# Reordering the third layer, the starts of the expert loops and the output projection in a four-layer kernel

## The diff under test

1. **Attention (`mha_block`).** The projection of a window is cut into its two token tiles: tile 0 in step 7 as before, tile 1 in step 0 of the next window, before `turn_x`. DVE's add moves from step 7 to the next step 0, behind its maxima and ahead of the moments.
2. **Expert loops (`moe_block`).** SP loads three experts up front and ACT none at expert 0. Of the pads only SP's first and ACT's second stand before the loop; ACT writes pad e+2 at the head of expert e (at the end of a pass those of the next); POOL writes none. PE reads one bound before the loop and the bound of expert e+1 at the head of expert e; the filler is one run of 18 calls, 24 with GLU and 28 in a second pass, where it was 8 (16 in a second pass). POOL adds `beta` to five windows before it waits for the bounds of the first pass, and to three at the head of the second. PE waits for `summed` in a second pass. POOL's priming stores read constants, not `X`.
3. **Third layer (`l2`).** POOL: `normalize(w+2)` before `z_root_of(w+3)`. ACT: `squared_relu` before `squares`. DVE: `gate_rows` before `f_normalize`, the last two `weigh` before both statistics, those of z behind the first `mix`. PE: the two fills around `spread(w, 1)` go, but for the last window; two of four `values` stand behind `turn_f`; `turn_x` before `turn_m`.

The diff, with context cut:

```diff
--- before.py
+++ after.py
@@ -460,6 +460,7 @@
             if s == 0 and b >= 2:
+                add(b - 2)
                 vector.wait_ge(added, b - 1)
@@ -474,8 +475,6 @@
                     encode(b - 1, 1)
-            if s == 7 and 0 < b < B - 1:
-                add(b - 1)
         top(4 * B - 1)
@@ -611,15 +610,15 @@
 
-        def project_out(b):
+        def project_out(b, i):
             pe.wait_ge(encT_ready, b + 1)
...
             after(pe, rt.logits_read, b)
-            for i in range(TPB):
-                for c in range(DC):
-                    ins = pe.matmul(ps_q[:, i * D:(i + 1) * D], encT[:, c, i * P:(i + 1) * P], w[:, 3, c, :],
-                                    start=c == 0, stop=c == DC - 1)
-            ins.then_inc(out_done, 1)
+            for c in range(DC):
+                ins = pe.matmul(ps_q[:, i * D:(i + 1) * D], encT[:, c, i * P:(i + 1) * P], w[:, 3, c, :],
+                                start=c == 0, stop=c == DC - 1)
+            if i == TPB - 1:
+                ins.then_inc(out_done, 1)
 
@@ -659,6 +658,8 @@
                 values((u - 5) // 2)
+            if s == 0 and b >= 2:
+                project_out(b - 2, 1)
             if s == 0 and b + 1 < B:
@@ -679,10 +680,11 @@
             if s == 7 and 0 < b < B - 1:
-                project_out(b - 1)
+                project_out(b - 1, 0)
         scores(LAST)
         turn_maxima(4 * B - 1)
-        project_out(B - 2)
+        project_out(B - 2, 0)
+        project_out(B - 2, 1)
         scores(LAST + 1)
@@ -695,7 +697,8 @@
         keep_busy(pe, G, ps_s[0], 1)
-        project_out(B - 1)
+        project_out(B - 1, 0)
+        project_out(B - 1, 1)
 
@@ -1038,7 +1041,7 @@
 
-        for n in range(WB - 1):
+        for n in range(WB):
             load(sync, n)
@@ -1075,30 +1078,32 @@
 
+    def add_beta(pool, b):
+        x = X[:, TPB * b:TPB * (b + 1), :]
+        pool.tensor_tensor(x, x, beta[:, :].unsqueeze(1).to_broadcast([P, TPB, D]), ALU.add)
+
     def gpsimd_program(pool):
...
                 at_row = 2 * TOKENS + (3 + 3 * p + i) * R
-                pool.dma_start(G.yout[at_row:at_row + R, :], X[:, 0, :]).then_inc(at.stored[k], 16)
+                pool.dma_start(G.yout[at_row:at_row + R, :], G.consts[:, 0:D]).then_inc(at.stored[k], 16)
         rt.root(pool, B - 1)
...
 
-        pool.wait_ge(rt.ends_ready, 1)
-        rt.pad(pool, 0, pads[0], range(5, E))
+        if BOOST:
+            pool.wait_ge(affine_landed, 16)
+            for b in range(B // 2 + 1):
+                add_beta(pool, b)
         pool.wait_ge(rt.bounds_ready, 1)
-        if BOOST:
-            rt.pad(pool, 1, pads[1], range(E))
         for p, at in enumerate(passes):
+            if p:
+                for b in range(B // 2 + 1, B):
+                    add_beta(pool, b)
             away, width = (G.rows[1], ROW) if BOOST and p == 0 else (G.yout, D)
...
                 pool.wait_ge(laid, 16 * B)
-            if p:
-                pool.wait_ge(affine_landed, 16)
-                for b in range(B):
-                    x = X[:, TPB * b:TPB * (b + 1), :]
-                    pool.tensor_tensor(x, x, beta[:, :].unsqueeze(1).to_broadcast([P, TPB, D]), ALU.add)
             with pool.Fori(0, (count + 1) >> 1) as j:
@@ -1121,7 +1126,7 @@
         act.wait_ge(rt.ends_ready, 1)
-        rt.pad(act, 0, pads[0], range(1, 5))
+        rt.pad(act, 0, pads[0], (1,))
         if leaving:
@@ -1137,10 +1142,14 @@
                 n = E * p + e
-                if n + WB - 1 < E * len(passes):
+                if e + 2 < E:
+                    rt.pad(act, p, pads[p], (e + 2,))
+                elif p + 1 < len(passes):
+                    rt.pad(act, p + 1, pads[p + 1], (e + 2 - E,))
+                if n and n + WB - 1 < E * len(passes):
                     if e:
                         act.wait_ge(at.y_done, PRIMED + lo)
-                    elif p:
+                    else:
                         act.wait_ge(passes[0].y_done, PRIMED + count)
@@ -1313,10 +1322,8 @@
             prime(pe, at.xT_done, at.h_done, at.y_done)
-            ends = []
-            for e in range(E):
-                ends.append(end_of(pe, p, e))
-                keep_busy(pe, G, PS[7], 1)
+            ends = [end_of(pe, p, 0)]
+            keep_busy(pe, G, PS[7], 28 if p else 24 if GLU else 18)
 
@@ -1325,14 +1332,14 @@
 
-            if p:
-                keep_busy(pe, G, PS[7], 8)
             transposes(0)
...
                 pe.wait_ge(weights_landed[q], 16 * (UP + 1) * (n // WB + 1))
+                if e + 1 < E:
+                    ends.append(end_of(pe, p, e + 1))
                 with pe.Fori(lo, hi) as j:
@@ -1344,7 +1351,7 @@
                     transposes(j + 1)
-                    pe.wait_ge(at.y_ready, PRIMED + j)
+                    pe.wait_ge(at.summed if p else at.y_ready, PRIMED + j)
                     for i, half in enumerate(HALVES):
@@ -1979,11 +1986,10 @@
                     f_root(w_ - LAG)
-                if w_ + 3 < B:
-                    z_root_of(w_ + 3)
                 if w_ + 2 < B:
...
                 if w_ + 3 < B:
+                    z_root_of(w_ + 3)
                     z_add(w_ + 3)
@@ -2080,10 +2086,11 @@
                     act.preload_act_table_set("sigmoid_and_others")
+                if w_ >= LAG:
+                    squared_relu(w_ - LAG)
                 if now:
...
                 if w_ >= LAG:
-                    squared_relu(w_ - LAG)
                     receptance(w_ - LAG)
@@ -2297,20 +2304,21 @@
                     weigh(w_, 1)
+                if more:
+                    gate_rows(w_ + 1)
                 if w_ >= LAG:
...
                 if more:
-                    gate_rows(w_ + 1)
                     gates_in(w_ + 1)
-                if w_ + 2 < B:
-                    mean_and_var(w_ + 2)
-                if w_ + 3 < B:
-                    z_mean_and_var(w_ + 3)
                 if now:
...
                     weigh(w_, 3)
+                if w_ + 2 < B:
+                    mean_and_var(w_ + 2)
                 if w_ >= LAG:
                     mix(w_ - LAG, 1, k_mixed)
+                if w_ + 3 < B:
+                    z_mean_and_var(w_ + 3)
                 if more:
@@ -2508,22 +2516,23 @@
                     spread(w_, 1)
-                if now and w_:
+                if w_ == B - 1:
                     fill(w_, 1)
...
                     qk(w_, 1)
-                    values(w_, 0)
-                    values(w_, 1)
                 if w_ == B:
...
                     keep_busy(pe, G, ps_o[0], 5)
+                if now:
+                    values(w_, 0)
+                    values(w_, 1)
                 if w_ == 0:
-                    fill(w_, 2)
+                    fill(w_, 1)
                 if now:
@@ -2543,10 +2552,10 @@
                     fill(w_, 4)
+                if w_ + 2 < B:
+                    turn_x(w_ + 2)
                 if more:
                     turn_m(w_ + 1)
-                if w_ + 2 < B:
-                    turn_x(w_ + 2)
```

## What the kernel has to compute

```python
x = x + L0_xattn(layernorm(x), ctx, mask)   # 4 query heads of 64, one key/value head
x = x + L0_ffn(layernorm(x))                # 8 experts, top 2, relu, weighted
x = x + L1_xattn(layernorm(x), ctx, ctx)    # 16 heads of 16, projections with biases
x = x + L1_ffn(layernorm(x))                # below
x = x + L2_xattn(layernorm(x), ctx, ctx)    # mLSTM: gates, q k^T * exp(decay) , per-head layernorm
x = x + L2_ffn(layernorm(x))                # RWKV mix: r * (square(relu(k)) @ W_v.T)
x = x + L3_xattn(layernorm(x), ctx, ctx)    # 16 heads of 16
x = x + L3_ffn(layernorm(x))                # 8 experts, top 2, a * silu(b) @ W_out
# L1_ffn(x): expert of choice 1 on x, then expert of choice 2 on x + 0.5 * (its output),
# both summed with the gates' weights; returns layernorm(x + sum) * gamma + beta
# L2_ffn: step = x_prev - x along the tokens; x_r, x_k = mixtures of x and x_prev by mu_r, mu_k
```

## The kernel as it stood

| what | value |
|---|---|
| median of 3 runs | 1415.19 us (1411.68 to 1415.5) |
| profiled execution | 1412.58 us |
| its span | 1410.6 us |
| mean granted clock of TensorE | 0.962 |
| PE busy | 1255.1 us (89%), 9884 instructions |
| PE's weight loads | 1003.2 us (71%) |
| DVE, ACT, POOL busy | 851.2 (60%), 472.5 (33%), 472.2 (33%) |
| costliest PE groups | up projection L1342 264.6, down projection L1351 199.3, scores L559 150.0 |
| keep_busy L150 | 100.7 us in 348 records |

### One profiled run, no edit

One profiled execution on the slowest core, in us unless ns is written; L12 is line 12 of the kernel. 1 busy time (PEld: TensorE's weight loads), 2 busy tenths in 40 slices (PEclk: granted clock), 3 DMA queues, 4 the chain that ended last, 5 costly groups with the idle time before them and its releaser, 6 DMA issues. The chain is left out here.

```text
span 1410.6 us, 31497 instructions
## 1 busy us (share of the span) xinstructions
PE 1255.1 (89%) x9884; PEld 1003.2 (71%) x9884; DVE 851.2 (60%) x2809; ACT 472.5 (33%) x1119; POOL 472.2 (33%) x452
## 2 busy tenths in 40 slices
PE   4999789997899998799898899898899998799995
PEld 3777589995566665598787666776566665599994
DVE  6788444445677776344575477664566776366663
ACT  3556111112556554011111244443555554011110
POOL 1244612223224434422322256532134343222231
PEclk9999899998999999899999999999999999899998
DMA  9001334322101301564554100000001111645523
GB/s 309 36 24 40 113 112 137 126 65 75 46 24 39 133 33 54 198 196 140 169 180 144 47 14 1 1 1 23 8 24 40 33 44 46 226 94 138 138 48 86
DMA packets 86180, 120.07 MB, mean 85 GB/s; under 512 B 11248, under 2 KB 63600, under 8 KB 85776
## 3 DMA queue, kind: packets, MB, share of 16 engines
q1 hardware_dynamic: 45984, 51.53, 12.0%
q10 hardware_dynamic: 25856, 35.14, 7.8%
q0 software_dynamic: 14224, 31.92, 7.8%
HBM read 82.53 MB, written 38.13 MB: 86 GB/s over the span
## 5 line engine op out<-in xcount | busy, mean ns | idle before, releaser
L1342 PEld LDWEIGHTS bank<-f_xT,f_up 128*128 128x128 f32 x2144 | 263.2, 197 | 8.8 <-DVE f_xT L1216 3.7
L1342 PE MATMUL bank<-f_xT,f_up 128*128 128x128 f32 x2144 | 264.6, 280 | 2.1 <-DVE f_xT L1216 2.1
L415 DVE TENSOR_REDUCE mha_nmax<-bank 128x2 f32<-128x512 f32 x256 | 170.1, 686 | 112.4 <-PE bank L559 85.6
L1351 PE MATMUL bank<-f_down,f_hT 128*128 128x256 f32 x832 | 199.3, 382 | 1.7 <-DVE f_z L1289 1.4
L308 ACT ACTIVATE l_took<-bank 128x512 f32<-128x512 f32 x256 | 138.9, 598 | 143.6 <-PE bank L567 143.6
L559 PE MATMUL bank<-l_took,mha_q 32*128 32x256 f32 x1024 | 150.0, 411 | 40.6 <-DVE mha_nmax L415 28.9
L1351 PEld LDWEIGHTS bank<-f_down,f_hT 128*128 128x128 f32 x832 | 150.6, 191 | 21.0 <-DVE f_z L1289 2.3
L1109 POOL DMA_INDIRECT yout<-f_y,f_to x66 | 81.3, 1232 | 245.3 <-DVE f_y L1293 108.1
L559 PEld LDWEIGHTS bank<-l_took,mha_q 32*128 32x128 f32 x1024 | 91.4, 190 | 81.0 <-DVE mha_nmax L415 54.5
L567 PE MATMUL bank<-l_took 32*128 32x256 f32 x1024 | 145.5, 406 | 0.7 <-ACT l_took L308 0.7
L1156 ACT ACTIVATE f_hT<-bank,f_b 128x128 f32<-128x128 f32 x148 | 46.2, 363 | 280.9 <-PE bank L1342 280.9
(11 more groups left out here) (294 smaller groups left out, 2268.0 us busy)
## 6 DMA issues: line engine op xcount, KB each, us to landing
f_up<-in_W ACTq DMA_DIRECT2D x26, 512.0 KB, 4.8
l_took<-rows SPq DMA_DIRECT2D x91, 132.0 KB
f_down<-in_W ACTq DMA_DIRECT2D x20, 512.0 KB, 5.7
l_took<-rows SPq DMA_DIRECT2D x21, 264.0 KB, 2.7
ring<-yout SPq DMA_DIRECT2D x8, 512.0 KB, 4.1
mha_ctxT<-in_ctxT SPq DMA_DIRECT2D x16, 256.0 KB, 2.8
f_up<-in_W SPq DMA_DIRECT2D x6, 512.0 KB, 5.7
f_up<-in_V ACTq DMA_DIRECT2D x6, 512.0 KB, 4.4
```

Source lines behind the costliest of these rows:

```text
L415: vector.tensor_reduce(nmax[:, p, :, at], ps_s[n % 2][:, :].rearrange("p (k s) -> p k s", s=S), AX.X, ALU.min).then_inc(max_ready, 1)
L1342: ins = pe.matmul(into, up[q][i][:, c, m * P:(m + 1) * P], xT[:, c, :], start=c == 0, stop=c == DC - 1)
L1351: ins = pe.matmul(ps_y[:, 0:D], hT[:, m, :], down[q][:, m, :], start=m == 0, stop=m == HC - 1)
```

## Expected

PE was taken as the bound, so edits pay where it waits: attention scores, expert starts, the third layer's loop. −6.0 −16.8 +2.1 +3.0 = −17.7 from 1412.58 gives 1394.9, a median of about 1396; range 1386 to 1408.

## Timing with the edit

New time over old: 0.9885, so faster.

The changed kernel takes 1397.88 us in the median (1395.36 to 1400.19, 4 runs), the kernel before 1414.02 beside it (1411.68 to 1415.5). The ratio is 0.9885, with a 95% interval of 0.9864 to 0.9905: 16 us faster. The forecast was 1396 in a range of 1386 to 1408. The profiled execution took 1400.19 us, 2.3 over its own median.

The account below looks back on a forecast made before the run.

Parts of the forecast that it names:

- Attention, −6.0 forecast: Second and fourth layer: splitting the projection lets scores start earlier, −3.0 us a layer; bounds 0 and −8.
- 0.63: Attention: gain in us per window from PE's own work, in 5 windows a layer, less about 0.15 for the last two.
- Starts, −16.8 forecast: Expert passes start earlier and warm: layer 0 −5.4, layer 1 −6.4 and −2.9, layer 3 −2.1 us.
- +0.9: Layer 3's expert start: filler ends at 1225.0, so the up projection starts 0.9 us later, but warm.
- layer 0's (−2.4): Layer 0's first expert tile: warm up projection 1.8 us less, transposes and down projection 0.3 to 0.6 less.
- The reason I gave for x: Expert starts: x is fetched late beside pads and weights; without most pads it is in place near 177 in layer 0.
- The early load of these weights, which I counted at 0: Expert starts: SP loading a third expert before the loop instead of ACT a little later changes nothing, 0 us.
- x stays late because three experts are asked for first: Rival at expert starts: weights, not pads, slow x's fetch; 3.0 and 2 us lost, total about 1402; chance 0.13.
- the 0.3 us that I gave for it: Layer 1's first copy of x on DVE: by the lock rule it would wait for POOL's beta adds, 0.3 us or so.
- Register loads, +2.1 forecast: PE's loads at expert boundaries: 0.1 us each for 21 boundaries, 0 in the last pass; bounds 0 and 18.2.
- Third layer, +3.0 forecast: POOL's normalize ahead of z's root lengthens windows 2 to 4 by 1.0 us each; windows 5 and 6 gain; bounds −12, +12.
- the shift that I forecast: Third layer: z's two products on POOL come at 869.6 and 870.9 instead of 868.62 and 869.96, shifting DVE's lock by 1.0.

Follow-up runs that it names:

- short_fill: Changed kernel with the filler back at its old number of calls (8 in a first pass, 16 in a second), as one run; 1400.69 us.
- loads_front: Changed kernel with PE reading all eight bounds of a pass ahead of the filler, none at the experts' boundaries; 1422.78 us.
- pads_early: Changed kernel with the third layer's new order only in windows 5 and 6, and POOL's and ACT's early pads put back ahead of the loops; 1396.44 us.
- weights_late: Changed kernel with the third layer's new order only in windows 5 and 6, and ACT loading the third expert at expert 0 again; 1397.57 us.
- att_only: Kernel before the change with only the attention projection cut into halves; 1409.41 us, ratio 0.9980.
- pool_undone: Changed kernel with z's root before normalize again on POOL in the third layer; 1402.74 us.
- pool_and_fill: Changed kernel with z's root before normalize again on POOL and one filler call back on PE in windows 1 to 7; 1410.5 us.
- fill_back: Changed kernel with one filler call (0.7 us) back on PE before turn_z in windows 1 to 7 of the third layer; 1401.07 us.
- z_next: Changed kernel, third layer's new order only in windows 5 and 6, with z's products on POOL moved to the head of the next window; 1406.47 us.

## Looking back

### Why the prediction was right, point by point

**Attention, −6.0 forecast.** The mechanism held: step 0's scores wait for the maxima, 0.38 us, step 1's for nothing, the add is hidden. The term was small by a fifth: the windows' sum is 3.6 a layer. It is made up otherwise than I had it: about 0.45 in each of four windows, where I had 0.63, and 0.9 in the one ahead of them and in the one behind. The stages themselves moved by 3.7 and 5.9; the 2.2 over that in the fourth layer is within what identical code differs in that stage.

**Starts, −16.8 forecast, −14.6 measured.** Layer 0 −2.9 and −0.9, layer 1 −4.4 and −2.0, second pass −0.5 and −2.1, layer 3 +1.0 and −2.9. Seven of eight terms are within 0.4, one of them by luck: by the numbers of the prediction, 13 × 0.43 + 35 × 0.215 from 1213.08, layer 3's filler would have ended at 1226.2 and not at 1225.0, which makes its start +2.1 and not +0.9; and with one and the same code that start came 12.8 to 14.6 us behind the bounds, against 13.5 before. The cold first tile, which `short_fill` shows by itself, is right; the one term that failed is layer 0's (−2.4): that tile was warm (2.05 for the up projection) but waited 1.14 in the middle of its down projection, for DVE, which stood 1.16 in "issue". With the bounds read on PE ahead of the loop it is 3.84, so the load at the head of expert 0 takes part; how it reaches DVE is open.

The reason I gave for x was half right: I named the pads, and it was pads and the third expert's weights together. The early load of these weights, which I counted at 0, is worth 0.8 to 0.9 at the starts of layers 0 and 1. The rival "x stays late because three experts are asked for first" fell. In layer 1 DVE's first copy of x took longer than by rows of before, 1.95 us:

```profile
577.35 1.95 DVE L1235 COPY f_xt<-l_took 128x256 f32<-128x256 f32 x1 [7.63 <-DMA l_took<-rows]
```

This copy stands beside POOL's adds of beta, and the 0.3 us that I gave for it beside the rule of the Trainium skill ("SBUF — State Buffer", "Who interferes with whom") was too small: it is 1.66. It costs nothing more, for PE's filler ended at the same time.

**Register loads, +2.1 forecast.** The loops behind the first tiles became 5.8 longer: 1.0 in layer 0, 1.5 and 2.6 in layer 1's passes, 0.8 in layer 3. Layer 0's 1.0 is the loads, shown by `loads_front`: 0.14 for each of seven, near the 0.1 that I took. (A boundary before cost 0.12, 3.85 against 3.73, and not the 0.05 to 0.07 that I read.) The 1.5 of layer 1's first pass is not: it was 70.0 in `loads_front`, 71.2 in `pads_early` and 70.7 in `weights_late`, and 68.3 in `att_only`. The term that was mis-sized is the one for what moved into the loops, loads, pads and weights: +2.1 forecast, 5.8 measured. But none of the three undone alone gave layer 1's 1.5 back, and its cause stays open. The second pass took 69.1, in a spread of 67.6 to 71.7 among the kernels that share its code (66.6 before, 68.6 in `att_only`), so that its 2.6 can't be put down to anything. No run tests the wait for `summed` or the split of the beta adds by itself.

**Third layer, +3.0 forecast, +3.9 measured.** The size was near, the reason was incomplete in two ways. The order on POOL was not the cause by itself but went with the order on DVE (`pool_undone`, `pool_and_fill`). And I had no term for the clock: where it holds, z's products start 11.3 behind the window's start instead of 10.8 and the period is 20.75, 0.55 longer (I had 1.0); in windows with falls it is up to 23.0. The falls came with the new order, in windows in which the old one had none; that the dropped filler is their cause is not shown (`fill_back`), and `pool_and_fill` had falls with the filler in. Windows 5 and 6 gained 1.3 and 2.4, where I had 1.2 and 1.8, and window 7 lost 0.8, where I had 1.5. Rows of the changed kernel in window 3, PE at half clock and then DVE's two locked operations:

```profile
850.55 1.87 PE L2378 MATMUL bank<-l_ctxT,kept_gates 128*8 128x256 f32 x4
852.22 1.91 PE L2378 MATMUL bank<-l_xnT,kept_gates 128*8 128x256 f32 x4
```

```profile
864.46 1.26 DVE L2201 TENSOR_TENSOR l_g<-l_z,l_top 128x8 f32<-128x8 f32 x1
...
865.89 1.18 DVE L2230 SCALAR_TENSOR_TENSOR l_norm<-l_norm 128x8 f32<-128x8 f32 x1
```

The gates' matmuls, which took 1.03 for four (in `z_next` still), take 1.87. L2230 takes 1.18 as before, and L2201, which reads two SBUF tiles too, has grown from 0.34 to 1.26, with POOL's product at 864.43. So z's two products now lock two operations of DVE for their whole length, where it was one and 0.17 of another. The products start 13.5 behind this window's start; the shift that I forecast is there, but most of it comes from the clock.

**The sum.** −12.5 in span for the one profiled execution, of which +2.6 lies in layer 0's unchanged attention; −16.1 between the medians, where the sum had −17.7. The nearness owes something to luck. Without layer 0's +2.6 the parts give 9.6 us won in the attention layers instead of 6.0, of which 2.2 is within what one code differs by, 14.6 at the starts instead of 16.8, and 5.8 and 3.9 lost in the loops and the third layer instead of 2.1 and 3.0: errors of 1 to 4 us with both signs. And −17.7 from 1412.58, plus the 2.6 from profiled to median, is 1397.5; the 1396 that I wrote down doesn't come out of these numbers (the 1414.02 of the later runs would have given 1396.3).

### What to carry to other kernels

A filler is judged by the clock behind it and by when the data comes: 20 to 32 more filler records made three of four first tiles 1.8 to 2.8 us shorter, but in the second pass, where the filler outlasted the wait, 2.0 of the 2.5 went into a later start. One call of 0.7 us put back in each window of a loop costs 0.25 to 0.45 where the clock is safe, and no gain from it is shown. Run the same code several times before you read a clock effect: one third layer had periods of 20.7 to 23.0 us in the same windows. Reordered queues of several engines are one edit: POOL's order undone alone made it worse, while all of the new order, kept only in the windows where z's work is absent, gave the shortest third layer (194.1 to 195.6 us) and the lowest median. Put register loads where work is already queued, for bare they cost 1.0 us each.

### What the runs showed of the hardware that I had not expected

- A DVE instruction with one SBUF tile as input can be locked out by POOL as well: the normalization by two scalars took 2.64 us instead of 0.73 beside two POOL products, and the copy of x 1.95 instead of 0.29 beside the adds of beta (0.29 again in `weights_late`, where it came after them). The Trainium skill ("SBUF — State Buffer", "Who interferes with whom") names copies and tensor_scalar among the operations that can be; both rows agree.
- Not every POOL instruction that reads SBUF locks. In `pool_undone` and `pool_and_fill` DVE's small operations with two SBUF inputs took 0.17 to 0.27 us beside POOL's normalize, a tensor_scalar that reads `X`; beside z's products, which are tensor_tensor, they took up to 1.27.
- A register load by PE, 0.3 us by its own record, holds the array for 1.0 us where nothing is queued, with the register arithmetic that goes with it.
